# Decoder layer on one core: self-output copies on ScalarE, the last batch's keys and values later

**Trace summary.** The page is one execution under the profiler, slowest core; times in us unless marked ns, Lnnn a source line. Parts: engine busy times, 40 slices in busy tenths (PEclk is TensorE's granted clock), DMA queues, the critical chain, the costliest instruction groups (busy, mean ns, idle before and its releaser), DMA issues.

```text
span 428.0 us, 9995 instructions
## 1 busy us (share of the span) xinstructions
PE 386.3 (90%) x3950; PEld 265.0 (62%) x3950; DVE 188.9 (44%) x538; ACT 269.1 (63%) x341; POOL 94.8 (22%) x214
## 2 busy tenths in 40 slices
PE   5798697978998999899999999999899999989993
PEld 2686575645564444466667766657676666667792
DVE  2777677538787001031223324222232412257776
ACT  3774455646777779677777777877677787612220
POOL 8939526611221003000000303000030120012300
PEclk9999899989999999999999999999999999999998
DMA  7211853675565989554525534152323000000000
GB/s 245 98 59 59 108 119 97 87 173 157 170 109 114 110 159 109 141 107 99 82 40 72 79 51 62 28 78 45 54 40 62 2 14 2 2 0 2 12 2 12
DMA packets 22711, 32.76 MB, mean 77 GB/s; under 512 B 2712, under 2 KB 15960, under 8 KB 22616
## 3 DMA queue, kind: packets, MB, share of 16 engines
q1 hardware_dynamic: 22256, 31.91, 39.5%
q10 hardware_dynamic: 408, 0.20, 0.3%
HBM read 23.58 MB, written 5.44 MB: 68 GB/s over the span
## 4 chain that ended last, share of the span: by engine, by line
PE 69%; DVE 9%; issue 8%; ACT 7%; DMA 4%; SPq 1%; ACTq 1%; DVEq 0%
PE ps L696 21%; PE ps L681 18%; PE ps L725 12%; PE ps L736 6%; ACT probs L946 5%; DMA kst<-key_parts 3%; PE ps L575 3%; PE ps L523 2%; PE ps L479 1%; PE ps L515 1%; PE ps L587 1%; DVE mid L1288 1%; DMA xsT<-in_xT 1%; ACT mid L912 1%; SPq L368 1%
## 5 line engine op out<-in xcount | busy, mean ns | idle before, releaser
L946 ACT ACTIVATE probs<-ps 128x1024 f32<-128x1024 f32 (+1 forms) x208 | 201.5, 1024 | 76.0 <-PE ps L681 75.5
L681 PE MATMUL ps<-qst,kst 96*128 96x256 bf16 (+1 forms) x832 | 112.5, 274 | 8.1 <-ACT probs L946 5.1
L696 PE MATMUL ps<-probs,vst 128*9 128x256 f32 (+1 forms) x1664 | 105.0, 383 | 2.9 <-issue 2.7
L681 PEld LDWEIGHTS ps<-qst,kst 96*128 96x128 bf16 (+1 forms) x832 | 75.1, 99 | 50.3 <-ACT probs L946 26.4
L725 PE MATMUL ps<-xsT,late 128*128 128x256 f32 x288 | 73.2, 384 | 4.0 <-DVE mid L1288 2.7
L696 PEld LDWEIGHTS ps<-probs,vst 128*9 128x9 f32 (+1 forms) x1664 | 39.3, 91 | 48.3 <-issue 19.4
L315 POOL TENSOR_TENSOR root<-rstd 128x2 f32<-128x2 f32 x30 | 6.2, 207 | 246.3 <-DVE rstd L1153 237.7
L1288 DVE SCALAR_TENSOR_TENSOR mid<-mid,ps 128x512 f32<-128x512 f32 x36 | 24.8, 688 | 79.4 <-ACT mid L912 79.4
L725 PEld LDWEIGHTS ps<-xsT,late 128*128 128x128 f32 x288 | 50.0, 190 | 12.6 <-DVE mid L1288 3.6
L912 ACT ACTIVATE mid<-ps 128x512 f32<-128x512 f32 x36 | 21.6, 600 | 30.9 <-PE ps L725 30.9
L736 PE MATMUL ps<-late,mid 128*128 128x128 f32 x288 | 39.2, 277 | 1.4 <-DVE mid L1294 1.0
(11 more groups left out here) (155 smaller groups left out, 312.5 us busy)
## 6 DMA issues: line engine op xcount, KB each, us to landing
kst<-key_parts SPq DMA_DIRECT2D x144, 100.1 KB
key_parts<-late SPq DMA_DIRECT2D x12, 300.0 KB, 4.0
late<-in_w_moe SPq DMA_DIRECT2D x9, 384.0 KB, 15.7
late<-in_ctxT SPq DMA_DIRECT2D x4, 800.5 KB, 12.3
qst<-qparts SPq DMA_DIRECT2D x33, 64.0 KB
key_parts<-late SPq DMA_DIRECT2D x4, 300.8 KB, 4.4
kst<-kst SPq DMA_DIRECT2D x2, 300.4 KB
xsT<-in_xT SPq DMA_DIRECT2D x1, 512.0 KB, 3.7
```

What stands on the lines that cost most here:

```text
L681: last = pe.matmul(ps[0:LK[k], 2 * (m % 2) + j // 2, (j % 2) * S:(j % 2 + 1) * S], kst[0:ROWS, s, j, 128 * k:128 * k + LK[k]], qst[0:ROWS, ...
L696: last = pe.matmul(ps[32 * j:32 * j + VW, O_BANK, 0:S], vst[0:LK[k], b, k, HG * g + j, :], probs[0:LK[k], m % NP, j * S:(j + 1) * S], star ...
L946: sc.activation(probs[0:LK[k], m % NP, :], ps[0:LK[k], 2 * (m % 2):2 * (m % 2) + 2, :].rearrange("p b n -> p (b n)"), ACT.Exp, scale=SCALE ...
```

**Timings so far.**

| what | value |
| --- | --- |
| median of 3 runs (lowest to highest) | 431.76 us (428.41 to 435.62) |
| the profiled execution: time, span | 429.95 us, 428.0 us |
| TensorE matmul (PE) busy | 386.3 us, 90% |
| ScalarE (ACT) busy | 269.1 us, 63% |
| VectorE (DVE) busy | 188.9 us, 44% |
| GpSimd (POOL) busy | 94.8 us, 22% |
| expert weights: loads, KB each, median time to landing | 9, 384.0 KB, 15.7 us |
| a group's keys: DMAs in all, KB each (9 per group) | 144, 100.1 KB |

**Computes.**

```python
x = _layernorm(x + attn(x))          # chunked self attention, 16 heads, chunks of 128, plus attention over chunk means
x = _layernorm(x + xattn(x, ctx))    # cross attention, 16 heads of 8, 4 x 256 queries, 4 x 1601 keys
x = _layernorm(x + ffn(x))           # top 2 of 8 SwiGLU experts, plus a shared expert
# x: (4, 256, 128) f32; ctx: (4, 1601, 128) f32
...
scores = jnp.einsum('bhqd,bhkd->bhqk', q, k) / jnp.sqrt(jnp.asarray(HEAD_DIM, q.dtype))
attn = jax.nn.softmax(scores, axis=-1)
out = jnp.einsum('bhqk,bhkd->bhqd', attn, v)
```

**Change tried.** The copies of the self attention's output move from VectorE to ScalarE, after the tick's two exponentials. Keys and values 12 to 15 (the last batch) move from steps 23 to 36 to steps 34 to 55. Batches 1 and 2 are judged together at step 31 and batch 3 alone at step 60, each with its own exact path. The steps are taken two by two only in 44 to 71. On the DMA queue, group 5 comes after the store of key chunk 12, and five experts (the shared one and 4 to 7) are loaded ahead of group 6, the other four ahead of group 7.

```diff
-PAIRED = (44, 76)
+PAIRED = (44, 72)
-EXPERTS = (SHARED,) + tuple(range(E))
+EXPERTS = (SHARED,) + tuple(range(4, E)) + tuple(range(4))
...
         if n > 6:
-            add((7 * n - 37) // 2, "keys", n)
-        add((7 * n - 33) // 2, "values", n)
+            add((7 * n - 37) // 2 if n < 12 else 34 + 6 * (n - 12), "keys", n)
+        add((7 * n - 33) // 2 if n < 12 else 37 + 6 * (n - 12), "values", n)
...
-        add(9 + 9 * b, "bound", b)
-    add(40, "gap", 1)
-    add(43, "exact2", 1)
+        add((18, 27, 57)[b - 1], "bound", b)
+    add(31, "gap", 1)
+    add(33, "exact2", 1)
+    add(60, "gap", 2)
+    add(63, "exact2", 2)
...
-        judged_batches = ((0,), tuple(range(1, B)))
+        judged_batches = ((0,), (1, 2), (3,))
...
-            for n in range(9, 13):
+            for n in range(9, 12):
                 store_keys(n)
             load_group(4)
+            exact_keys(1)
+            store_keys(12)
+            load_group(5)
             for n in range(13, 16):
                 store_keys(n)
-            load_group(5)
-            exact_keys(1)
...
                 if q < 8:
-                    for i in range((0, 3)[q - 6], (3, E + 1)[q - 6]):
+                    for i in range((0, 5)[q - 6], (5, E + 1)[q - 6]):
...
                 load_group(q)
+                if q == 6:
+                    exact_keys(2)
+                    sp.wait_ge(shift_split, 3)
...
+            def copy_self_o(w):
...
+                sc.activation(osb[:, b % 2, 2 * gg:2 * gg + 2, :], ps[:, O_BANK, :].rearrange("p (g n) -> p g n", g=2), ACT.Copy).then_inc(o_copied, 1)
...
                     self_exp(2 * w + 1)
+                if w:
+                    copy_self_o(w - 1)
...
-            def copy_self_o(w):
...
-                ve.tensor_copy(osb[:, b % 2, 2 * gg:2 * gg + 2, :], ps[:, O_BANK, :].rearrange("p (g n) -> p g n", g=2)).then_inc(o_copied, 1)
...
-                if w:
-                    copy_self_o(w - 1)
```

More of the change, by code:

```diff
@@ L190, in temps @@
             return [base[:, i * S:(i + 1) * S] for i in range(4)]
-        judged_batches = ((0,), tuple(range(1, B)))
-        exact_shift = ((pflat[0:H, 6 * N:6 * N + S], pflat[0:H, 6 * N + S:6 * N + 2 * S]), (mid[0:H, 0:3 * S], mid[0:H, N:N + 3 * S]))
+        judged_batches = ((0,), (1, 2), (3,))
+        exact_shift = ((pflat[0:H, 6 * N:6 * N + S], pflat[0:H, 6 * N + S:6 * N + 2 * S]), (late[0:H, 0:2 * S], late[0:H, 2 * S:4 * S]), (late[0:H, 0:S], late[0:H, S:2 * S]))
         def max2(c):
-            base = (pflat, late)[c]
+            base = (pflat, late, late)[c]
             return (base[:, 0:2402].bitcast(BF16)[:, 0:PARTS * L].rearrange("p (i n) -> p i n", i=PARTS),
@@ L230, in build @@
         gap = sb("gap", [128, 8])
-        wide = sb("wide", [1, 3], I32)
+        wide = sb("wide", [1, 4], I32)
         rinv = sb("rinv", [128, CHUNKS, H])
@@ L252, in build @@
         shifts_redone = [sem(f"shifts_redone{c}") for c in range(2)]
+        ctx_restored = sem("ctx3_restored")
         o2_copied = sem("o2_copied")
@@ L276, in build @@
         max2_loaded, max2_q_ready, max2_scored, max2_taken, max2_turned = (
-            [sem(f"{n}{c}") for c in range(2)] for n in ("max2_loaded", "max2_q_ready", "max2_scored", "max2_taken", "max2_turned"))
+            [sem(f"{n}{c}") for c in range(3)] for n in ("max2_loaded", "max2_q_ready", "max2_scored", "max2_taken", "max2_turned"))
         scored, exp_done, av_done = sem("scored"), sem("exp_done"), sem("av_done")
@@ L391, in stack_shifts @@
                 if b >= 2:
-                    sp.wait_ge(shift_split, 2)
+                    sp.wait_ge(shift_split, b)
                 sp.wait_ge(q_rows, 1)
@@ L404, in exact_keys @@
                     if c:
-                        until_filled(sp, ("keys", 4 * B - 1), ("values", 4 * B - 1))
+                        until_filled(sp, ("keys", 8 + 4 * c - 1), ("values", 8 + 4 * c - 1))
+                    if c == 1:
+                        sp.wait_ge(ctx_loaded[1], 16 * 2)
                     for i, b in enumerate(judged_batches[c]):
@@ L413, in exact_keys @@
                     sp.wait_ge(max2_taken[c], 2 * H * len(judged_batches[c]) + 6)
[L414 to L417, removed]
+                    if c < 2:
+                        sp.wait_ge(q_stacked[c], 16 * (PARTS * PARTS + PARTS))
+                        for i in range(PARTS):
+                            sp.dma_start(qst[i:i + 1, c, :, :], shp[:, i, batch(c)]).then_inc(shifts_redone[c], 16)
+                        sp.wait_ge(shifts_redone[c], 16 * PARTS)
+                    if c == 1:
+                        sp.dma_start(ctxs[:, 1, :], ctxT[3]).then_inc(ctx_restored, 16)
+                        sp.wait_ge(ctx_restored, 16)
             def copy_ones(s):
@@ L660, in exact_maxima2 @@
                     pe.wait_ge(max2_taken[c], tiles * H + 2)
-                    pe.wait_ge(shifts_redone[c], 16 * PARTS)
+                    if c < 2:
+                        pe.wait_ge(shifts_redone[c], 16 * PARTS)
+                    if c == 1:
+                        pe.wait_ge(ctx_restored, 16)
             issued = [0]
@@ L863, in self_exp @@
                 sc.activation(probs[:, u % 4, :], ps[:, 2 * (u % 2):2 * (u % 2) + 2, :].rearrange("p b n -> p (b n)"), ACT.Exp, scale=SCALE).then_inc(s1_exp, 1)
+            def copy_self_o(w):
+                b, gg = divmod(w, 2)
+                sc.wait_ge(s1_av, 2 * w + 2)
+                if gg == 0 and before("turn_o", 1, b):
+                    until_filled(sc, (*before("turn_o", 1, b), 1))
+                sc.activation(osb[:, b % 2, 2 * gg:2 * gg + 2, :], ps[:, O_BANK, :].rearrange("p (g n) -> p g n", g=2), ACT.Copy).then_inc(o_copied, 1)
             def turn_n_out(x, b):
@@ L908, in tanh_out @@
                 if k == 0:
-                    sc.wait_ge(shift_split, 2)
+                    sc.wait_ge(shift_split, 3)
                 if k >= 2:
@@ L1204, in bound_out @@
                 until_copied(ve, ("bound", b))
-                if b == 0:
-                    ve.tensor_reduce(gap[0:H, 2:3], temps(b)[2][0:H, :], AX.X, ALU.max).then_inc(gap2_max, 1)
-                else:
-                    w = done(ve.tensor_reduce(gap[0:H, 3 + b:4 + b], temps(b)[2][0:H, :], AX.X, ALU.max))
-                if b == B - 1:
+                if b in (0, 3):
+                    ve.tensor_reduce(gap[0:H, (2, 4)[b // 3]:(3, 5)[b // 3]], temps(b)[2][0:H, :], AX.X, ALU.max).then_inc(gap2_max, 1)
+                else:
+                    w = done(ve.tensor_reduce(gap[0:H, 4 + b:5 + b], temps(b)[2][0:H, :], AX.X, ALU.max))
+                if b == 2:
                     ve.wait_ge(dve, w)
-                    ve.tensor_reduce(gap[0:H, 3:4], gap[0:H, 4:7], AX.X, ALU.max).then_inc(gap2_max, 1)
+                    ve.tensor_reduce(gap[0:H, 3:4], gap[0:H, 5:7], AX.X, ALU.max).then_inc(gap2_max, 1)
                 split(b, shp[:, :, batch(b)], temps(b)[2][0:H, :], temps(b)[3][0:H, :], bound_split)
@@ L1237, in shift2 @@
                     ve.wait_ge(bound_split, 3 * (batches[-1] + 1))
-                    ve.wait_ge(q_stacked[c], 16 * (PARTS * PARTS + PARTS))
+                    if c < 2:
+                        ve.wait_ge(q_stacked[c], 16 * (PARTS * PARTS + PARTS))
                     ve.tensor_copy(shift, ps[0:H, 0:2, :].rearrange("p b n -> p (b n)")[:, 0:128 * tiles]).then_inc(max2_taken[c], 1)
```

**Forecast.** TensorE was taken to set the pace from the cross steps on. Copies 2 us gained, keys and values -3 and +2.5, two-by-two some tenths, expert loads +1: about -2, giving 429.5 us, range 423 to 436.

**Effect.** New time over old: 0.9849, so faster.

| | before | after |
| --- | --- | --- |
| median of 4 runs (lowest to highest) | 430.09 us (428.40 to 435.62) | 422.44 us (421.97 to 423.87) |
| profiled execution: time, span | 429.95, 428.0 us | 422.17, 420.0 us |
| PE / ScalarE / VectorE busy | 386.3 / 269.1 / 188.9 us | 383.4 / 272.5 / 185.0 us |

The ratio is 0.9849, with a 95% interval of 0.9803 to 0.9895: about 6.5 us of 430.

The account below looks back on a forecast made before the run.

Parts of the forecast that it names:

- The copies bring 2 us: Self stage, 20 to 72 us: eight copies of 0.684 us leave VectorE, 5.5 us together, mostly off the path; 2 us gained.
- The sum: Prediction's tally of terms: copies 2 us gained, keys and values -3 and +2.5, expert loads +1, total about -2.
- Keys and values: 3 us less, 2.5 us back: Last batch's 7.2 us of PE work leaves one cross-step stretch (-3), returns before step 44 and in the two-by-two stretch (+2.5).
- Ending two by two at 72 is worth some tenths: Cross steps: ending the two-by-two order at 72 gains some tenths of a us.
- Expert weights later, a wait of 0 to 5 us, +1: Expert loads begin about 17 us later; key groups 6 and 7 queue behind until about 203 us, step 91 near 198; +1.

**Why the prediction had the direction and missed the size.**

The main cause of the gain is the move of the eight copies from VectorE to ScalarE, which no longer lets a copy that waits for PE hold up the first norm: on one chip the whole change took 0.9865 of the time before, and with the copies alone put back on VectorE 0.9952, so they carry 3.7 of 5.8 us. Moved alone they won 2.2 us, as much as the rest of the change without them (2.1 us); so that they are the larger part is likely and not clear of the noise. The rest is the later keys and values with the shorter two-by-two range, 2.9 us in the step times of every trace that has both.

The forecast was 2.3 us faster, 429.5 us of 431.76; measured were 422.44 us beside 430.09, and by the ratio of 0.9849, which counts fewer runs, 6.5 us. The direction and the change of under 2% were right; the size was a third of the measured one, and the median lies 0.6 us under the low end of 423 that was given (the ratio applied to 431.76 gives 425.2, above it).

- **"The copies bring 2 us."** Mis-sized. Step 16 of the cross stage starts at 94.06 and 95.29 us in two traces with the copies on ScalarE, and at 98.65, 98.83 and 99.18 in three with all copies in their old place on VectorE: 4.2 us between the means. By the times the copies were worth 2.2 us alone and 3.7 in company. The forecast counted busy time (8 x 0.684 us), guessed its share, and took PE's idle time in the self stage for short waits. The row to read was VectorE's idle time in front of a copy: 2.58 us spent waiting for PE, with the first norm behind it in the queue and PE waiting 3.22 us for that norm, and then running 32 score matmuls at half clock, in 3.14 us instead of 2.06. The sum also ended at the self stage's last step. The keys of group 1 can only be asked for then, so their loads move with it (issued at 68.93 instead of 71.71 us) and do not eat the gain. PE's wait of 2.38 us for them at step 13 is gone after, but steps 0 to 13 took 18.59 us beside 19.04, as a half-clock stretch from 74 to 78 us slowed the steps ahead; the gain is in steps 13 to 16, 6.24 us instead of 8.35, where the half clock behind the wait went.
- **Order or load.** With only the copy ahead of the first norm put behind it, still on VectorE, the norm started at 42.71 us and the time did not change (ratio 1.0004, 0.9957 to 1.0051): the transposes of the copied output, which come first in PE's order, then waited for the copy until 49.39 us. The trace is kinder: step 16 started at 95.85 us in it, and its execution took 426.49 us where the median was 428.99. So a second engine is the change that gained in the times, and how much of its gain another order would bring is open. The Trainium skill, "TensorE: Matmul & The Clock Gate", section "Architectural detail: the array is 16× 32×32, not 1× 128×128", calls the queues of ScalarE and VectorE strictly first in, first out; the trace agrees, with 2.58 us in which VectorE stood at a copy while the norm behind it was ready.
- **"Keys and values: 3 us less, 2.5 us back."** Both terms were near: steps 16 to 44 fell by 2.83 us and steps 44 to 68 rose by 2.02, in every trace with the new order. Missed was a third one: steps 68 to 72 fell from 6.54 to 4.86 us. Before, PE paused for 1.21 us in the middle of its matmuls there, with no releaser in the trace; the pause is gone in all four traces with the new order. Why is not shown.
- **"Ending two by two at 72 is worth some tenths."** Held: 0.4 us in steps 72 to 80.
- **"Expert weights later, a wait of 0 to 5 us, +1."** The cost was not in the time. The weights are issued 13 us later (153.5 us), but each lands in 7.1 us instead of 15.7 (medians), and there is no wait for them or for groups 6 and 7 in the first trace. The forecast wait did come once: in a second trace of the changed kernel, of an execution that the ratio leaves out, group 7's keys came 3.25 us late at step 91, the very step that the forecast named, and the steps from 80 on took 4.9 us longer.
- **Open: what part is clock.** The granted clock falls to half one to four times between 18 and 100 us in each trace, at 50 and 91 us before, at 74 us after, at 18 and 42 us with the copies alone. Two things speak against it as the main part. In four traces the clock had been at half at the same places, 18 to 22 and 42 to 46 us, ahead of the first norm, which ended at 51.2 and 51.5 us where a copy on VectorE stood before it, and at 48.5 and 48.6 with the copies on ScalarE. And on one chip the runs that the ratios count had one mean granted clock, 0.985, with the kernel before, with the copies back and with the whole change, and took 429.2, 427.1 and 423.9 us on average. Matmuls put into the two waits kept the clock up there and won nothing (ratio 1.0007); but the clock fell elsewhere, and the added matmuls outlasted the waits (by 0.65 us at the norm), so that does not price it.

**What to carry to other kernels.**

Look for idle time of an engine in front of an instruction that waits for another engine, and ask what stands behind it in the same queue: a busy share of 37 of 52 us hid that a copy held up a norm. Before reordering, check that the held instruction's own readers don't then wait; here moving it to an engine with room spared both. A filler put into a wait must end before the wait does, or it sets the time itself. Follow a stage's gain into what its end releases, above all loads into its buffers, and compare step times between traces, those with the half clock at the same places first: they show parts of 0.4 to 2.8 us that medians with a spread of 7 us can't.

**What the runs showed of the hardware.**

- VectorE's small steps were slower beside GpSimd: one 128x2 step of the norm took 0.50 us at 44.78 us, while GpSimd ran its 128x256 masks (up to 45.3 us), and 0.16 us at 46.80, behind them. So a norm that started 3.07 us earlier ended only 1.52 us earlier. That GpSimd is the reason is read from the overlap, not tested by a run without the masks. The Trainium skill, "SBUF — State Buffer", section "Who interferes with whom", says that VectorE instructions with two inputs in SBUF contend with GpSimd instructions that read SBUF; the trace agrees in this row.
- Half clock came without a long wait ahead: after, the granted clock is 0.57 from 74 to 78 us, and PE's longest single idle time in the 6 us before that is 0.76 us:

```profile
70.31 0.61 PE L697 MATMUL ps<-qst,kst 96*128 96x256 bf16 x4 [0.68 <-ACT probs L971]
71.23 0.61 PE L697 MATMUL ps<-qst,kst 96*128 96x256 bf16 x4 [0.30 <-ACT probs L971]
72.13 0.44 PE L621 MATMUL ps<-cst,on 128*128 128x128 f32 x2 [0.30 <-DVE on L1155]
73.33 0.71 PE L629 MATMUL ps<-wself,onT 128*128 128x128 f32 x4 [0.76 <-ACT onT L892]
...
75.43 2.96 PE L712 MATMUL ps<-probs,vst 128*9 128x256 f32 x32
```
